# A routed patch convolution: gate sums taken from the image a group ahead, the normalisation moved to ScalarE, indices loaded lot by lot

## The edit

The gate's sums come from the padded image instead of from the windows, and the gate of group g+2 with its logits is done in the course of group g; routing of group g+1 stands at the head of VectorE's turn, ahead of the finish of group g-1. ScalarE normalises. Each engine loads the registers for one lot's indices at a time. GpSimd no longer fills the patch buffers with ones: the one row of ones that each channel needs is loaded by two DMAs of 1 MB at the start. The weight table is laid out by three engines in shorter pieces. GpSimd spreads the probabilities, by patch instead of by pixel. In the SyncE queue the next image load comes ahead of the patch reads, with a fifth image buffer, and the stores come last.

```diff
+XB = 5
...
-        PBM = [sb(f"PBM{i}", [128, KEEP * W]) for i in range(3)]
+        PTWO = [sb(f"PTWO{u}", [128, 2]) for u in range(2)]
+        PBM = [sb(f"PBM{i}", [128, SPREAD]) for i in range(3)]
+        PARTS = sb("PARTS", [128, SEG * SPREAD])
 
         conv_bank = [bank(f"conv_bank{i}") for i in range(NCB)]
...
+        def lay_even(e):
+            return (bass.AP(WP, e * E * PAIR, [[E * E * PAIR, KP], [PAIR, E], [1, NW]]),
+                    bass.AP(BLK, e * NW, [[H * W, KP], [0, E], [1, NW]]))
+
+        def lay_odd(e):
+            return (bass.AP(WP, e * PAIR + NW, [[E * E * PAIR, KP], [E * PAIR, E], [1, NW]]),
+                    bass.AP(BLK, e * NW, [[H * W, KP], [0, E], [1, NW]]))
+
...
+            load_x(0)
+            load_x(1)
+            load_x(2)
+            load_x(3)
             write_windows(0)
-            sp.wait_ge(ones_set, 1)
             read_patches(0)
             write_windows(1)
-            sp.wait_ge(ones_set, 2)
             for g in range(GROUPS):
+                if g > 0 and g + 3 < GROUPS:
+                    if g + 3 >= XB:
+                        sp.wait_ge(out_stored, 32 * (g + 3 - XB + 1))
+                    load_x(g + 3)
                 if g + 1 < GROUPS:
                     read_patches(g + 1)
-                if g > 0:
-                    stores(g - 1)
-                if g > 0 and g + XB - 1 < GROUPS:
-                    sp.wait_ge(out_stored, 32 * g)
-                    load_x(g + XB - 1)
                 if g + 2 < GROUPS:
                     write_windows(g + 2)
+                if g > 0:
+                    stores(g - 1)
             stores(GROUPS - 1)
             sp.wait_ge(out_stored, 32 * GROUPS)
...
-            def copies(g, lot, index):
+            def copies(g, lot):
                 at = g * LOTS + lot
+                index = pick_rows(pool, g, POOL_AT + lot * POOL_PAIRS, POOL_PAIRS)
                 if at >= RING:
                     pool.wait_ge(conv_done, at - RING + 1)
                 for i in range(POOL_PAIRS):
                     last = nc.gpsimd.tensor_copy(WS[:, at % RING, ACT_PAIRS + i, :],
-                                                 WP[:, bass.ds(index[lot * POOL_PAIRS + i], PAIR)])
+                                                 WP[:, bass.ds(index[i], PAIR)])
                 last.then_inc(pool_copied, 1)
 
-            nc.gpsimd.memset(XG[0][:], 1.0).then_inc(ones_set, 1)
+            def spread(g):
+                pool.wait_ge(own_ready, g + 1)
+                if g > 0:
+                    pool.wait_ge(spread_ready, g)
+                if g > 2:
+                    pool.wait_ge(out_ready, 2 * (g - 2))
+                span = [CONST[:, C_SPAN + SPREAD * i:C_SPAN + SPREAD * (i + 1)] for i in range(2)]
+                nc.gpsimd.tensor_scalar(PARTS[:, 0:SPREAD], span[0], PTWO[g % 2][:, 0:1], None, ALU.mult)
+                nc.gpsimd.tensor_scalar(PARTS[:, SPREAD:], span[1], PTWO[g % 2][:, 1:2], None, ALU.mult
+                                        ).then_inc(pool_chain, 1)
+                pool.wait_ge(pool_chain, g + 1)
+                nc.gpsimd.tensor_tensor(PBM[g % 3][:], PARTS[:, 0:SPREAD], PARTS[:, SPREAD:], ALU.add
+                                        ).then_inc(spread_ready, 1)
+
             pool.wait_ge(table_loaded, 16)
-            nc.gpsimd.tensor_copy(bass.AP(WP, 0, [[E * E * PAIR, 128], [E * PAIR, E], [PAIR, E], [1, NW]]),
-                                  bass.AP(BLK, 0, [[H * W, 128], [NW, E], [0, E], [1, NW]])).then_inc(pairs_laid, 1)
-            nc.gpsimd.memset(XG[1][:], 1.0).then_inc(ones_set, 1)
-            pool.wait_ge(pairs_laid, 2)
+            for e in range(E):
+                last = nc.gpsimd.tensor_copy(*lay_even(e))
+            last.then_inc(pairs_laid, 1)
+            pool.wait_ge(pairs_laid, 3)
             for g in range(GROUPS):
                 pool.wait_ge(index_ready, g + 1)
-                index = pick_rows(pool, g, POOL_AT, LOTS * POOL_PAIRS)
                 for lot in range(LOTS):
-                    copies(g, lot, index)
+                    copies(g, lot)
+                    if lot == 1:
+                        spread(g)
 
 
...
             def deviation(g):
                 dve.wait_ge(root_ready, g + 1)
-                then_next(nc.vector.tensor_tensor(NEWT[:], ROOT[:], ROOT[:], ALU.mult))
-                then_next(nc.vector.tensor_tensor(NEWT[:], NEWT[:], VAR[:], ALU.mult))
+                then_next(nc.vector.tensor_scalar(NEWT[:], ROOT[:], ROOT[:], VAR[:], ALU.mult, ALU.mult))
                 then_next(nc.vector.tensor_scalar(NEWT[:], NEWT[:], -0.5, 1.5, ALU.mult, ALU.add))
-                then_next(nc.vector.tensor_tensor(RSTD[:], ROOT[:], NEWT[:], ALU.mult))
-
-            def normalise(g):
-                if g > 0:
-                    dve.wait_ge(windows_ready, g)
-                inside = bass.AP(XN, PITCH + 1, [[PITCH * PITCH, 128], [PITCH, H], [1, W]])
-                nc.vector.tensor_scalar(inside, XT[g % XB][:].rearrange("p (h w) -> p h w", w=W),
-                                        MV[:, 0:1], RSTD[:],
-                                        ALU.subtract, ALU.mult).then_inc(normalised, 1)
+                if g > 0:
+                    dve.wait_ge(normalised, g)
+                then_next(nc.vector.tensor_scalar(RSTD[:], ROOT[:], NEWT[:], None, ALU.mult))
+                nc.vector.tensor_scalar(NEGMR[:], MV[:, 0:1], RSTD[:], -1.0, ALU.mult, ALU.mult).then_inc(rstd_ready, 1)
 
             def gate(g):
-                dve.wait_ge(windows_ready, g + 1)
-                nc.vector.tensor_reduce(SUMS[:], WIND[:].rearrange("p (k w) -> p k w", k=NP),
-                                        AX.X, ALU.add).then_inc(sums_ready, 1)
+                dve.wait_ge(normalised, g + 1)
+                nc.vector.tensor_reduce(
+                    bass.AP(ROWSUM, 0, [[NB * PITCH, 128], [NB, H + 2], [1, KEEP]]),
+                    bass.AP(XN, 0, [[PITCH * PITCH, 128], [PITCH, H + 2], [PS, KEEP], [1, WIN]]), AX.X, ALU.add)
+                then_next(nc.vector.tensor_copy(bass.AP(ROWSUM, KEEP, [[NB * PITCH, 128], [NB, H + 2]]),
+                                                bass.AP(XN, W, [[PITCH * PITCH, 128], [PITCH, H + 2]])))
+                nc.vector.tensor_reduce(
+                    SUMS[:].rearrange("p (v h) -> p v h", v=NB),
+                    bass.AP(ROWSUM, 0, [[NB * PITCH, 128], [PS * NB, NB], [1, NB], [NB, WIN]]),
+                    AX.X, ALU.add).then_inc(sums_ready, 1)
                 dve.wait_ge(sums_ready, g + 1)
                 if g > 0:
...
                                                          CONST[0:GN, C_CODE:C_CODE + E], ALU.is_ge, ALU.mult))
                 nc.vector.tensor_reduce(LPICK[0:GN], LCODE[0:GN], AX.X, ALU.min)
+
+            def probability(g):
                 dve.wait_ge(exp_done, g + 1)
                 nc.vector.reciprocal(PROB[0:GN], LSUM[0:GN]).then_inc(pick_ready, 1)
...
                     dve.wait_ge(pool_copied, LOTS * (g - 1))
+                    dve.wait_ge(spread_ready, g - 1)
                 nc.vector.tensor_scalar(IDX[g % 2][:], pick_bank[0:1, 8:8 + INDICES], float(E * (E + 1) * PAIR),
                                         float((E * E - 1) * PAIR), ALU.add, ALU.min).then_inc(index_ready, 1)
-                then_next(nc.vector.tensor_copy(PTWO[:], pick_bank[:, 0:SEG]))
-                span = [CONST[:, C_SPAN + KEEP * W * i:C_SPAN + KEEP * W * (i + 1)] for i in range(2)]
-                then_next(nc.vector.tensor_scalar(PBM[g % 3][:], span[0], PTWO[:, 0:1], None, ALU.mult))
-                then_next(nc.vector.scalar_tensor_tensor(PBM[g % 3][:], span[1], PTWO[:, 1:2], PBM[g % 3][:],
...
                 dve.wait_ge(lot_turned, (g + 1) * LOTS)
                 blocks = bass.AP(YT, 0, [[2 * NP * C, 128], [NB, KEEP], [1, KEEP], [NP * C, 2], [NP, C]])
-                then_next(nc.vector.transpose(
-                    bass.AP(BLK, 0, [[H * W, 128], [PS * W, KEEP], [PS, KEEP], [W, PS], [1, PS]]), blocks))
+                then_next(nc.vector.transpose(BLK[:].rearrange("p (v h s q) -> p v h s q", v=KEEP, h=KEEP, s=2), blocks))
+                dve.wait_ge(spread_ready, g + 1)
+                patches = BLK[:].rearrange("p (k w) -> p k w", w=PIX)
+                prob = bass.AP(PBM[g % 3], 0, [[SPREAD, 128], [1, SPREAD], [0, PIX]])
+                then_next(nc.vector.scalar_tensor_tensor(patches, patches, 0.0, prob, ALU.max, ALU.mult))
                 for v in range(KEEP):
-                    prob = bass.AP(PBM[g % 3], v * W, [[KEEP * W, 128], [0, PS], [1, W]])
-                    strip = BLK[:, v * PS * W:(v + 1) * PS * W].rearrange("p (i h) -> p i h", i=PS)
-                    last = nc.vector.scalar_tensor_tensor(strip, strip, 0.0, prob, ALU.max, ALU.mult)
-                then_next(last)
-                for q in range(2):
-                    rows = XT[g % XB][:, q * HALF:(q + 1) * HALF]
```

(196 more changed lines are left out.)

4 lines of the change are left out of this document (1 added, 3 removed).

## The computation

```python
# x: (32, 32, 32, 32) fp32.  E = 8 experts, patches of 8x8 (PS = 8), each read with a border of one: 10x10
v = (x - mean_hw) / sqrt(var_hw + 1e-5)          # per image and channel
v = pad(v, 8 zeros below and to the right)       # 40x40: 5x5 patches, of which 4x4 are kept
patched = patchify(v, PS)                        # (32*25, C, 10, 10); a row is one patch
feat = patched.mean(axis=(2, 3))
logits = feat @ Wg + bg
routing = one_hot(argmax(logits)) * softmax(logits)
outs = [relu(conv3x3(patched, Wexp[e]) + bexp[e]) for e in experts]
y = unpatchify(sum_e routing[:, e] * outs[e])    # the inner 8x8 of each patch, then the first 32x32
return x + y
```

## Where the time went without the edit

| | before |
|---|---|
| median of 3 runs | 219.07 us (218.68 to 219.44) |
| profiled execution, its own time | 218.19 us |
| span of the profile | 216.1 us |
| PE matmul / weight load, busy | 113.6 us (53%) / 104.9 us (49%) |
| DVE / ACT / POOL, busy | 143.0 us (66%) / 81.8 us (38%) / 78.5 us (36%) |
| DMA moved | 44.91 MB; its main queue took 72.3% of 16 engines' span |
| instruction queue | 38 packets, 0.62 MB |
| chain that ended last | PE 40%, issue 25%, DVE 19%, ACT 6%, ACTq 4%, DMA 2%, POOLq 2% |

### One profiled run, no edit

The page is one execution under the profiler, slowest core; times in us unless marked ns, Lnnn a source line. Parts: engine busy times, 40 slices in busy tenths (PEclk is TensorE's granted clock), DMA queues, the critical chain, the costliest instruction groups (busy, mean ns, idle before and its releaser), DMA issues.

```text
span 216.1 us, 11088 instructions
## 1 busy us (share of the span) xinstructions
PE 113.6 (53%) x4880; PEld 104.9 (49%) x4880; DVE 143.0 (66%) x273; ACT 81.8 (38%) x242; POOL 78.5 (36%) x207
## 2 busy tenths in 40 slices
PE   0000309369358543795759543967457357566520
PEld 0000308369357543694759433966357357555420
DVE  3889794256992499367966598569916991394145
ACT  2391349019400780049202940294008700560000
POOL 9389439119200750049002910192008500580000
PEclk9999999976958799559556999596967976988985
DMA  6868998964599469968599559958798599602002
GB/s 226 328 257 209 272 325 190 231 160 167 152 283 253 156 248 242 244 190 320 134 268 279 166 201 290 244 161 311 184 245 244 243 254 239 183 6 100 6 3 97
DMA packets 82416, 44.91 MB, mean 208 GB/s; under 512 B 77889, under 2 KB 78017, under 8 KB 81345
## 3 DMA queue, kind: packets, MB, share of 16 engines
q1 hardware_dynamic: 81792, 43.21, 72.3%
q10 hardware_dynamic: 576, 1.00, 1.2%
HBM read 29.77 MB, written 14.43 MB: 205 GB/s over the span
## 4 chain that ended last, share of the span: by engine, by line
PE 40%; issue 25%; DVE 19%; ACT 6%; ACTq 4%; DMA 2%; POOLq 2%; POOL 0%; DVEq 0%
PE conv_bank L395 35%; DVE SUMS L216 6%; ACT WIND L325 5%; ACTq L101 3%; PE pick_bank L383 3%; DVE PROD L221 3%; DVE NEWT L202 2%; DMA XT<-x 2%; PE logit_bank L374 2%; DVE XN L210 2%; POOLq L101 2%; DVE GATE L223 1%; DVE BLK L263 1%; PE pick_bank L385 1%; DVE BLK L268 1%
## 5 line engine op out<-in xcount | busy, mean ns | idle before, releaser
L395 PE MATMUL conv_bank<-XG,WS 128*32 128x64 f32 x4800 | 102.6, 255 | 63.7 <-issue 57.7
L395 PEld LDWEIGHTS conv_bank<-XG,WS 128*32 128x32 f32 x4800 | 94.1, 133 | 70.1 <-issue 69.8
L165 POOL COPY WS<-WP 128x192 f32 x200 | 59.6, 351 | 110.2 <-issue 94.6
L335 ACT COPY WS<-WP 128x192 f32 x200 | 52.1, 349 | 53.7 <-issue 45.4
L216 DVE TENSOR_REDUCE SUMS<-WIND 128x25 f32<-128x2500 f32 x8 | 22.1, 2758 | 12.5 <-ACT WIND L325 12.4
L257 DVE STREAM_TRANSPOSE YT<-conv_bank 128x320 f32<-128x320 f32 x40 | 19.2, 500 | 14.5 <-PE conv_bank L395 14.4
L245 DVE TENSOR_SCALAR IDX<-pick_bank 1x57 int32<-1x57 f32 x8 | 1.6, 206 | 30.5 <-PE pick_bank L385 30.5
L325 ACT COPY WIND<-XN 128x2500 f32<-128x2500 f32 x8 | 18.9, 2357 | 1.7 <-DVE XN L210 1.7
L374 PE MATMUL logit_bank<-GATE,CONST 128*100 128x8 f32 x32 | 5.0, 264 | 27.1 <-DVE GATE L223 27.1
L374 PEld LDWEIGHTS logit_bank<-GATE,CONST 128*100 128x100 f32 x32 | 4.2, 203 | 28.0 <-issue 21.7
L263 DVE STREAM_TRANSPOSE BLK<-YT 128x1024 f32<-128x1024 f32 x8 | 17.2, 2155 | 0.1
(11 more groups left out here) (28 smaller groups left out, 50.0 us busy)
## 6 DMA issues: line engine op xcount, KB each, us to landing
XG<-windows SPq DMA_DIRECT2D x24, 1000.0 KB, 10.2
windows<-WIND SPq DMA_DIRECT2D x8, 1250.0 KB, 5.0
XT<-x SPq DMA_DIRECT2D x8, 512.0 KB, 4.4
out<-XT SPq DMA_DIRECT2D x16, 256.0 KB, 4.5
CONST<-consts ACTq DMA_DIRECT2D x1, 390.0 KB, 4.7
BLK<-wtab ACTq DMA_DIRECT2D x1, 384.0 KB, 9.6
WGS<-wgs ACTq DMA_DIRECT2D x1, 200.0 KB, 6.3
BG<-bg ACTq DMA_DIRECT2D x1, 4.0 KB, 8.2
```

The costliest lines, as they stand in the source:

```text
L165: last = nc.gpsimd.tensor_copy(WS[:, at % RING, ACT_PAIRS + i, :], WP[:, bass.ds(index[lot * POOL_PAIRS + i], PAIR)])
L335: last = nc.scalar.copy(WS[:, at % RING, i, :], WP[:, bass.ds(index[lot * ACT_PAIRS + i], PAIR)])
L395: last = nc.tensor.matmul(o, WS[:, at % RING, n % LOT * 2 + b // 2, column:column + C], taps, start=kx == 0, stop=kx == TAPS - 1)
```

## Measured

Change in run time: -5.4%.

The changed kernel takes 204.84 us (median) against 219.06 us for the kernel before; the ratio is 0.9455 with a 95% interval of 0.938 to 0.953. The profiled execution took 205.23 us, with a span of 203.2 us against 216.1 us. Ratios leave out single executions that ran in a slower state, so that a median of few executions can differ from its ratio.

The account below looks back on a forecast made before the run. SyncE's transfers and TensorE's convolutions run side by side from 33 to 208 us, TensorE at its own pace with late instructions; 219 - 10 (seven groups) - 4 (head) = 205 us, range 195 to 214.

Parts of the forecast that it names:

- the groups: Seven convolution laps averaging near 22.4 us: 1.5 us off each by the faster matmul pace, 10 us in all.
- the head: Ahead of the first convolution at 32.7 us: 7.7 us of VectorE standing and index loading saved, of which 4 us kept.
- its own pace: TensorE's convolutions under load: 28.0 matmuls a us, 29.3 where no gate holds it up; instructions arrive late, made no fewer.
- the last group: The eighth group of convolutions, at the end of the kernel: it and the finish stay as they are.
- The store wait: SyncE's loop: 4.0 us waiting for stores to land before the next image load and window write, taken away by the change.
- a share for the table pieces and the ones: At the start: table pieces ahead of ScalarE's first image and 2 MB of ones cut the 7.7 us saving to 4 us.
- The slower side: Denser transfers hold TensorE to 26.5 matmuls a us, ones delay first patches 4 us: about 223 us; chance of slower 0.10.

## Afterwards

### Why the prediction came out, and which of its steps did not

The time was right: 205 us was forecast, 204.84 us measured. Not all of its steps were, and that the sum came out is in part luck: the groups gave 3.7 us more than forecast, and the head 4.9 us less.

**The main cause.** The kernel before was held by two chains of nearly the same length, and the change lifts both. One is SyncE's own loop: patch reads, stores, the wait for them to land, image load, window write, and its landing before the next reads; 23.4 to 24.0 us in full laps. Each group needs one lap's patches, so this loop is a floor. In every lap the reads went within 0.06 us of the windows' landing, and the patches of the fourth to the seventh group landed only 1.7 to 2.5 us before TensorE began on them. The other goes from TensorE's picks behind lot 2 to the indices, all 25 register loads, the first copies and the windows, which the same write needs. In one lap of the kernel before they meet within 0.1 us (timeline: start us, us, engine, line):

```profile
118.74 2.35 ACT L325 COPY WIND<-XN 128x2500 f32<-128x2500 f32 x1
...
120.81 0.34 SPq L111 DMA_DIRECT2D XT<-x  x1
...
121.25 1.22 SPq L118 DMA_DIRECT2D windows<-WIND  x1
```

The windows are done at 121.09 (118.74 + 2.35), SyncE is through the image load at 121.15, and the write goes at 121.25. In the laps around it they end up to 1.8 us apart, now the one last and now the other. The runs show that lifting one of them alone is not enough. With SyncE's old order put back into the changed kernel it took 218.2 us (0.997 of the kernel before, interval 0.9925 to 1.0011), with full laps of SyncE of 23.5 to 24.2 us although the windows were ready 13 to 15 us ahead of the write; with the new order alone in the kernel before, 213.2 us (0.976, 0.965 to 0.987), and there SyncE, in the lap read from its longest execution, stood 6.2 us for the windows; with both lifted, 204.84 us (0.9455).

**The groups: 10 us forecast, 13.7 us measured.** The prediction held that TensorE goes its own pace, 28.0 matmuls a us under load before and 29.3 without the gate's waits, and counted 1.5 us for each of seven groups. The lap fell by 1.8 us (22.35 to 20.55), 12.6 us in seven, and the last group, which was to stay as it was, became 1.1 us shorter. The pace after came out near the forecast: about 610 matmuls in 20.55 us are 29.7 a us. The reason given for the pace before was wrong. Its two stretches, 616 and 644 matmuls in 22 us, differ by 28, and TensorE gets its instructions some 128 matmuls at a time, so they could not tell two paces apart. With the gate's waits alone taken out of TensorE's stream the kernel before still took 218.1 us (0.999, 0.995 to 1.003): they cost nothing while SyncE's loop was the floor. In the changed kernel no wait but "issue" is left to speak of in TensorE's convolutions (60.6 us, 0.7 us for VectorE), and waits for the gate do cost there: 24.2 us of them put in made it 25 to 27 us longer.

**The store wait.** The prediction said that the wait for the stores, 4.0 us in a lap, is taken away. It was moved: the image load still stands for the stores of two groups back, issued just ahead of it. In two laps the next patch reads still go right behind that load, 1.7 us after the windows' landing. What counts is that the window write no longer stands behind it: with the stores put ahead of the write in the changed kernel, but the load and its wait left at the head of the lap, it took 208.7 us (0.956, 0.945 to 0.966) and not 218.

**The head: 4 us gained forecast, 0.9 us lost.** The prediction took off VectorE's standing beside GpSimd's table copy and four fifths of the register loads, less a share for the table pieces and the ones. Both savings came: the indices were there at 20.38 us in place of 26.84 us. But another condition ended last, the first patches, which arrived at 33.57 us in place of 29.50 us, because the first window write was issued 1.1 us later and took 7.1 us in place of 4.4 us. With the 2 MB of ones left off the DMA queues and GpSimd filling the buffers again the write took 4.4 us and the patches arrived at 30.80 us; the kernel took 207.7 us, as VectorE's table copies stood beside the filling and the first convolution began at 35.65 us. That the ones lengthen the write was in the prediction, but as a share of a saving; patches 4 us late stood only in its slower case.

**The slower side**, denser transfers that hold TensorE to 26.5 matmuls a us, did not come about. The transfers were denser, 0.88 of the DMA engines' time against 0.84 between 32 and 185 us, but TensorE executed 29.6 matmuls a us there against 27.1; it fell to 25.5 in single stretches only. The sum of that case was wrong too: seven times 0.6 us and 4 us on top of 219 us make 227 us, not 223.

**What stays open.** TensorE's convolutions were busy for 95.1 us against 102.6 us, at a mean granted clock of 0.896 against 0.827, so that over half of the gain appears in the records as shorter matmuls. In the old order a higher clock gave nothing: with that order put back into the changed kernel the convolutions were busy for 98.3 us at a clock of 0.860, and the profiled execution took 218.1 us, as the kernel before. Nor do executions of the kernel before follow it (219.6 us at 0.804, 219.0 us at 0.857). What the clock gives in the new order was not tried. TensorE's pauses also go with the order of the transfers: 12 of the 37 distances between its instruction packets are over 5 us before, 11 without the gate's waits, 10 with the old order put back, 12 with the new order alone in the kernel before and 7 in the changed kernel. Whether late packets lengthen the lap or follow from it stays open. Nor were the order of routing, ScalarE's normalisation and the lot-by-lot loads taken apart.

### What to carry to other kernels

Where two chains must both arrive before a transfer goes, compare their ends in the trace: if they lie within a us or two, lifting either one moves the time little, and both have to go together. A wait that the profile shows on a busy engine is not a cost until a run without it is shorter. Put an issue queue's blocking waits behind what the next lap needs, and after a saving in the head ask what arrives next.

### What the runs showed of the hardware

TensorE's instructions come by DMA in packets: 38 packets and 0.62 MB for 9,760 matmuls and weight loads, 257 to a packet. That they bound the engine in the changed kernel is argued from how pauses and packets fit, and no run tried it. The last lots of the changed kernel, with the transfers almost silent:

```profile
182.69 1.99 PE L456 MATMUL conv_bank<-XG,WS 128*32 128x64 f32 x128 [1.35 <-issue]
186.86 1.99 PE L456 MATMUL conv_bank<-XG,WS 128*32 128x64 f32 x127 [2.17 <-issue]
190.19 1.99 PE L456 MATMUL conv_bank<-XG,WS 128*32 128x64 f32 x128 [1.34 <-issue]
```

Each 127 or 128 matmuls run for 1.99 us and are followed by a pause of 1.3 to 2.2 us. By the packets' own records the distance from one to the next is 3.3 to 4.2 us in this stretch, and over 5 us in 12 of the 37 distances before and 7 after, mostly around a window write or the first patch reads.

The Trainium skill, "Runtime: NRT & Kernel Launch", section "Instruction fetch mechanics", says that instructions are fetched in blocks of 256, ahead of their execution, at a cost that is mostly hidden. The packets agree with the size; the pauses that the profile puts down to no wait, 60.6 us of the convolutions' 161.7 us in the changed kernel, do not agree with "mostly hidden" for matmuls this small.

VectorE stood still beside long GpSimd operations: one multiplication of a 128x1 tile took 5.15 us beside the table copy of the kernel before, and two table copies 6.64 us beside a memset that filled a patch buffer, against 1.02 us without it.
